# Layer norm: the reciprocal root as one power on GpSimd instead of a bit trick with Newton steps

### What is the reference?

```python
def _layernorm(x, axis=-1, eps=1e-05):
    m = jnp.mean(x, axis=axis, keepdims=True)
    v = jnp.var(x, axis=axis, keepdims=True)
    return (x - m) / jnp.sqrt(v + eps)
...
    x = x + 0.5 * _L0_ffn_ref(_layernorm(x, axis=-1), ...)     # mixture of 64 experts
    x = x + _L0_attn_ref(_layernorm(x, axis=-1), ...)          # linear attention
    x = x + 0.5 * _L0_ffn_ref(_layernorm(x, axis=-1), ...)
    x = x + 0.5 * _L1_ffn_ref(_layernorm(x, axis=-1), ...)     # mixer over heads
    x = x + _L1_attn_ref(_layernorm(x, axis=-1), ...)          # softmax attention
    x = x + 0.5 * _L1_ffn_ref(_layernorm(x, axis=-1), ...)
```

### Which lines change?

`roots` runs on GpSimd alone, as an addition of eps and a power with the exponent -0.5, which a memset puts into a row of `rstd` once. All three kinds of roots go there: tiles 0 to 7, 8 to 13 and 14 to 15 of the norms that follow, and all 16 of the full ones. VectorE waits for `s_scale` ahead of its norms. The norms of tiles 8 to 13 no longer alternate with root steps.

```diff
--- before.py
+++ after.py
@@ -22,8 +22,6 @@
 TILES = TOKENS // P
 CHUNKS = DIM // P
 EPS = 1e-5
-RSQRT_BITS = float(0x5F3759DF)
-NEWTON = 3
 STORES = [(0, 8), (8, 12), (12, 14), (14, TILES)]
 
 
@@ -133,7 +131,7 @@
     xnT = sb("xnT", [P, CHUNKS, TOKENS])
     stats = sb("stats", [P, TILES, 6])
     mv = sb("mv", [P, TILES, 2])
-    rstd = sb("rstd", [P, 4, TILES])
+    rstd = sb("rstd", [P, 3, TILES])
     ident = sb("ident_sb", [P, P])
     ident_bf = sb("ident_bf", [P, P], BF16)
     AREA = 39200
@@ -161,6 +159,7 @@
     followed = {}
     AHEAD = TILES - 2
     s_stats, s_agg, s_scale = sem("ln_stats"), sem("ln_agg"), sem("ln_scale")
+    ln_counts = dict(agg=0, scale=0)
 
     def statistics(lo, hi):
         for t in range(lo, hi):
@@ -172,27 +171,11 @@
             ins = nc.vector.bn_aggr(mv[:, t, :], stats[:, t, :])
         return ins
 
-    def roots(eng, link, lo, hi, between=lambda: None):
-
-        var, r, e1, e2 = (rstd[:, i, lo:hi] for i in range(4))
-
-        def then(ins):
-            between()
-            link(ins)
-
-        then(eng.tensor_scalar(var, mv[:, lo:hi, 1], EPS, None, ALU.add))
-        then(eng.tensor_scalar(r.bitcast(U32), var.bitcast(U32), -0.5, RSQRT_BITS, ALU.mult, ALU.add))
-        for _ in range(NEWTON):
-
-            if eng is nc.vector:
-                then(eng.scalar_tensor_tensor(out=e1, in0=r, scalar=-0.5, in1=r, op0=ALU.mult, op1=ALU.mult))
-                then(eng.tensor_tensor(e2, e1, var, ALU.mult))
-                then(eng.scalar_tensor_tensor(out=r, in0=e2, scalar=1.5, in1=r, op0=ALU.add, op1=ALU.mult))
-                continue
-            then(eng.tensor_tensor(e1, r, r, ALU.mult))
-            then(eng.tensor_tensor(e2, e1, var, ALU.mult))
-            then(eng.tensor_scalar(e1, e2, -0.5, 1.5, ALU.mult, ALU.add))
-            then(eng.tensor_tensor(r, r, e1, ALU.mult))
+    def roots(link, lo, hi):
+
+        var, r, power = (rstd[:, i, lo:hi] for i in range(3))
+        link(nc.gpsimd.tensor_scalar(var, mv[:, lo:hi, 1], EPS, None, ALU.add))
+        return nc.gpsimd.tensor_tensor(r, var, power, ALU.pow)
 
     def layer_norm(s_ready, n_ready, before):
 
@@ -200,6 +183,9 @@
 
         s, base = shared_sems("ln", dict(xn=TILES, tr=TILES // 2, xnT=TILES // 2))
         turn = None if before in (None, "moe") else len(followed)
+        agg_base, scale_base = ln_counts["agg"], ln_counts["scale"]
+        ln_counts["agg"] += 1 if turn is None else AHEAD + 1
+        ln_counts["scale"] += 1 if turn is None else 3
 
         def normed(lo, hi):
             for t in range(lo, hi):
@@ -209,18 +195,22 @@
         def normed_ahead(v, t):
 
             if t >= 12:
-                v.wait_ge(s_scale, 2 * turn + 1)
+                v.wait_ge(s_scale, scale_base + 1)
                 normed(2 * (t - 12), 2 * (t - 11))
 
         if turn is not None:
             followed[before] = (turn, normed_ahead)
 
         def pool(e):
+            link = chains["pool"]
+            if before is None:
+                link(nc.gpsimd.memset(rstd[:, 2, :], -0.5))
             if turn is not None:
-                for i, (lo, hi) in enumerate(((0, 8), (8, AHEAD))):
-                    e.wait_ge(s_agg, turn * AHEAD + hi)
-                    roots(nc.gpsimd, chains["pool"], lo, hi)
-                    nc.gpsimd.memset(rstd[:, 2, lo:lo + 1], 0.0).then_inc(s_scale, 1)
+                for lo, hi in ((0, 8), (8, AHEAD)):
+                    e.wait_ge(s_agg, agg_base + hi)
+                    roots(link, lo, hi).then_inc(s_scale, 1)
+            e.wait_ge(s_agg, agg_base + (1 if turn is None else AHEAD + 1))
+            roots(link, 0 if turn is None else AHEAD, TILES).then_inc(s_scale, 1)
 
         def dve(v):
             link = chains["dve"]
@@ -228,15 +218,10 @@
 
             if turn is not None:
                 link(statistics(TILES - 1, TILES))
-                link(aggregates(AHEAD, TILES))
-                v.wait_ge(s_scale, 2 * turn + 2)
-                left = iter(range(8, AHEAD))
-
-                def norm_one():
-                    t = next(left, None)
-                    if t is not None:
-                        normed(t, t + 1)
-                roots(nc.vector, link, AHEAD, TILES, norm_one)
+                aggregates(AHEAD, TILES).then_inc(s_agg, 1)
+                v.wait_ge(s_scale, scale_base + 2)
+                normed(8, AHEAD)
+                v.wait_ge(s_scale, scale_base + 3)
                 normed(AHEAD, TILES)
                 return
             if before is None:
@@ -244,8 +229,8 @@
                     v.wait_ge(s_x[i], 16)
                     ins = statistics(4 * i, 4 * i + 4)
                 link(ins)
-            link(aggregates(0, TILES))
-            roots(nc.vector, link, 0, TILES)
+            aggregates(0, TILES).then_inc(s_agg, 1)
+            v.wait_ge(s_scale, scale_base + 1)
             normed(0, TILES)
 
         def act(e):
```

### What did one profiled run look like?

One profiled execution on the slowest core, in us unless ns is written; L12 is line 12 of the kernel. 1 busy time (PEld: TensorE's weight loads), 2 busy tenths in 40 slices (PEclk: granted clock), 3 DMA queues, 4 the chain that ended last, 5 costly groups with the idle time before them and its releaser, 6 DMA issues.

```text
span 1481.6 us, 23132 instructions
## 1 busy us (share of the span) xinstructions
PE 1320.2 (89%) x7912; PEld 595.3 (40%) x7912; DVE 1070.7 (72%) x2339; ACT 704.9 (48%) x929; POOL 203.9 (14%) x243
## 2 busy tenths in 40 slices
PE   4999889888986795889999899989998999999967
PEld 3454676744455442633233223322322232222153
DVE  6565642755567676988898788878888888888064
ACT  2212022232202336446666567666666666667932
POOL 0331020125100474520000000000000000000022
PEclk9999999899998896889999999999999999999988
DMA  9598071307950019922244304431442144310011
GB/s 330 179 359 346 1 285 64 103 16 298 372 201 0 2 64 222 180 76 41 43 83 83 58 27 83 83 47 38 83 83 45 40 83 83 48 36 1 0 57 58
DMA packets 65080, 159.16 MB, mean 107 GB/s; under 512 B 13919, under 2 KB 50881, under 8 KB 58561
## 3 DMA queue, kind: packets, MB, share of 16 engines
q1 hardware_dynamic: 63434, 152.45, 37.6%
q0 software_dynamic: 1536, 5.24, 1.2%
HBM read 139.62 MB, written 17.84 MB: 106 GB/s over the span
## 4 chain that ended last, share of the span: by engine, by line
PE 73%; DVE 15%; issue 5%; DMA 2%; ACT 2%; POOL 1%; SPq 0%; DVEq 0%; ACTq 0%; POOLq 0%
PE psum L1413 15%; PE psum L1357 15%; PE psum L1401 13%; PE psum L444 5%; DVE area L1610 4%; PE psum L559 4%; PE psum L460 3%; PE psum L504 3%; PE psum L526 2%; PE psum L843 2%; PE psum L1025 2%; DVE xn L206 1%; PE psum L430 1%; PE psum L265 1%; PE psum L854 1%
## 5 line engine op out<-in xcount | busy, mean ns | idle before, releaser
L1610 DVE TENSOR_REDUCE area<-psum 128x1 f32<-128x512 f32 x1024 | 646.1, 684 | 108.7 <-PE psum L1357 99.1
L1539 ACT ACTIVATE area<-psum 128x1024 f32<-128x1024 f32 x512 | 500.4, 1023 | 236.7 <-PE psum L1401 236.4
L1357 PE MATMUL psum<-area 96*128 96x512 bf16 x1024 | 362.8, 390 | 39.9 <-DVE area L1610 27.5
L1401 PE MATMUL psum<-area 99*128 99x512 bf16 x1024 | 306.7, 382 | 11.3 <-issue 8.3
L1413 PE MATMUL psum<-area 128*32 128x512 f32 x2048 | 272.7, 605 | 1.0 <-ACT area L1539 1.0
L1357 PEld LDWEIGHTS psum<-area 96*128 96x128 bf16 x1024 | 99.0, 97 | 342.6 <-DVE area L1610 248.2
L1401 PEld LDWEIGHTS psum<-area 99*128 99x128 bf16 x1024 | 96.0, 98 | 124.3 <-issue 26.2
L1726 POOL TENSOR_TENSOR area<-area 128x16 f32<-128x16 f32 x16 | 3.6, 224 | 738.1 <-DVE area L1634 738.1
L254 ACT COPY xnT<-psum 128x512 f32<-128x512 f32 x48 | 27.6, 586 | 139.5 <-PE psum L265 139.3
L444 PE MATMUL psum<-xnT,area 128*128 128x512 f32 (+1 forms) x192 | 86.0, 597 | 0.4 <-ACT area L578 0.4
L1413 PEld LDWEIGHTS psum<-area 128*32 128x32 f32 x2048 | 40.3, 108 | 104.0 <-issue 96.1
(11 more groups left out here) (229 smaller groups left out, 1342.3 us busy)
## 6 DMA issues: line engine op xcount, KB each, us to landing
area<-in_expert_rows SPq DMA_DIRECT2D x32, 2176.0 KB, 10.0
area<-k_parts SPq DMA_DIRECT2D x96, 256.0 KB, 9.3
area<-v_ones SPq DMA_DIRECT2D x16, 1024.0 KB, 14.7
area<-q_parts SPq DMA_DIRECT2D x96, 64.0 KB, 2.3
dispatch_table<-xn SPq DMA_DIRECT2D x2, 2048.0 KB, 8.6
area<-in_L_ffn_switch_w SPq DMA_DIRECT2D x16, 256.0 KB, 4.5
v_ones<-area SPq DMA_DIRECT2D x4, 1024.0 KB, 8.9
k_parts<-area SPq DMA_DIRECT2D x8, 384.0 KB, 3.1
```

What stands on the lines that cost most here:

```text
L1357: nc.tensor.matmul(bank[5 + (b + j) % 3], QS[b][0:STACK, h, qt * P:(qt + 1) * P], KS[b][0:STACK, h, kc * BLOCK:(kc + 1) * BLOCK], start=Tr ...
L1401: ins = nc.tensor.matmul(bank[h], KS[b][0:STACK_M, h, kt * P:(kt + 1) * P], QS[b][0:STACK_M, h, :], start=True, stop=True)
L1539: nc.scalar.activation(PT[kt % 2][:, 2 * pair:2 * pair + 2, :], psum[:, 2 * pair * 512:(2 * pair + 2) * 512].rearrange("p (h n) -> p h n", ...
L1610: nc.vector.tensor_reduce(mx[:, j // 4, j % 4:j % 4 + 1], bank[5 + (r + j) % 3], AX_X, ALU.max).then_inc(s["mxd"], 1)
```

### What were the times without the change?

| | |
|---|---|
| median of 3 runs | 1492.65 us (1484.32 to 1493.45) |
| the profiled execution's own time | 1483.81 us |
| its span | 1481.6 us |
| TensorE busy | 1320.2 us, 89% |
| VectorE busy | 1070.7 us, 72% |
| ScalarE busy | 704.9 us, 48% |
| GpSimd busy | 203.9 us, 14% |
| chain that ended last | TensorE 73%, VectorE 15%, issue 5%, DMA 2%, ScalarE 2%, GpSimd 1% |

### What did the forecast say?

Layer norms stand between chained layers with TensorE waiting, so shortening norms shortens the span. 3 us at three full norms plus 11.6 us at following norms, together some 15 us of 1492.65, give 1478 us, range 1468 to 1490.

### Faster or slower?

New time over old: 0.9912, so faster.

| | before | changed |
|---|---|---|
| median | 1490.70 us (1484.32 to 1493.45, 4 runs) | 1475.29 us (1474.09 to 1479.62, 4 runs) |
| ratio | | 0.9912, 95% interval 0.9884 to 0.9941 |
| profiled execution: own time, span | 1483.81, 1481.6 us | 1479.62, 1477.0 us |

Run again on another occasion beside 23 runs of the kernel before (median 1489.14 us), the changed kernel gave 1480.28 us and a ratio of 0.994 (0.9923 to 0.9958). So the gain is 13 us by the first ratio (1490.7 x 0.0088; the two medians lie 15.4 us apart) and 9 us by the second (1489.14 x 0.006); the intervals overlap.

A forecast was written before the change was run, and what follows sets the result against it.

The forecast's parts named there:

- within 1%: Whole kernel: the changed time lies within 1% of the time before, chance 0.45, against 0.44 for faster by over 1%.
- The gain at the following norms: Three norms close behind a layer: eight norms end near 1435.8 instead of 1439.7, 3.9 us, or 3.4 where transposes set pace.
- The wait of 0.9 us behind the first eight columns: One more wait at the norms that follow a layer, counted as 0.9 us of gain beside the three norms' 10.7 us.
- TensorE's transposes: Following norms: four transposes per pair of tiles take about 1 us against 0.8 us of norms, cutting 3.9 us to 3.4.
- the price of the power: GpSimd's power, shown in no row: supposed 0.6 to 1.0 us for 16 columns and 0.5 us for six.
- the three full norms: First norm and the two behind a MoE: hops, addition and power replace 2.30 us on VectorE, saving about 1.0 us each.
- The forecast's way to a slower kernel: A power costs GpSimd say 5 us; full norms lose 3.2 us each, following ones also lose; kernel 1517 us, slower 0.11.

### Why was the prediction right, and which term was not?

The forecast was 1478 us from 1492.65, a gain of 15 us with slightly better odds for "within 1%" than for more. The changed kernel took 1475.29 us; the measured gain is 13 us (ratio 0.9912, 0.9884 to 0.9941), and 9 us in a second comparison (0.994, 0.9923 to 0.9958).

The main cause of the measured gain: at the three norms that follow their layer tile by tile, the reciprocal root was a chain of 14 small linked operations on GpSimd (4.2 us) while VectorE and TensorE waited, and then one of 11 on VectorE that stretched the last norms. As an addition and a power it is over in 1.8 us, and the last two columns' root hides under the norms. From the start of the last statistics to the end of the last norm it took 7.85 to 7.86 us before and 4.00 to 4.01 us now, in each of the three. With the following norms put back alone the kernel took 1493.11 us, slower than before (1.0022, 1.0009 to 1.0035).

Point by point:

- The gain at the following norms was put at 3.9 us of VectorE's time each: measured 3.85. The wait of 0.9 us behind the first eight columns, which the forecast also took away, is gone in the changed kernel's last norm.
- TensorE's transposes were to hold this back to 3.4 us at two of the sites. They didn't: from the last statistics to the next layer's first matmuls 3.8 us were saved ahead of the second MoE (8.71 to 4.94, counted before from the end of the last transposes) and 4.1 us ahead of the softmax attention (9.47 to 5.38). The forecast took the pace of the transposes, 12 in 2.97 us, from a stretch at a granted clock of 0.50, the lower of TensorE's two levels (1.2 GHz), behind 3.75 us of idle time. At these two sites of the changed kernel TensorE had sat idle for 1.23 us, the granted clock was 1.00 (2.4 GHz), and 16 transposes ran in 2.80 us, close behind the norms. Ahead of the second MoE the first matmul now waits 0.33 us for a transfer (`in_pair_starts`), by the profile the last thing to arrive there; a shorter norm alone would gain nothing at that site in this profile.
- The step that failed is the price of the power, taken as 0.6 to 1.0 us for 16 columns and 0.5 us for six. It takes 2.94 and 1.34 us. So each of the three full norms (all 16 tiles at once, with eleven steps on VectorE before), forecast 1.0 us faster, became 1.1 to 1.2 us slower (3.42 to 3.48 us from the end of the aggregates to the first norm, against 2.33). Instead of a gain of 3 us there is a loss of 3.3; with the power at the full norms alone the kernel measured 3.3 us more than before. The forecast's way to a slower kernel supposed a power of 5 us; it takes 0.83 to 2.94 us, less than that at every width. At six columns the wrong price cost little, as the power lies nearly under VectorE's own last statistics and aggregates: a wait of 0.64 us was left.
- The sum with the right price is 3 x 3.85 + 0.9 - 3.3 = 9 us, which is what the second comparison measured and near the low end of the first's interval (8.8 us). That the forecast of 15 lay near the first one's 13 is luck: this one happened to measure more than the six norms contain. The sum leaves out TensorE's clock behind the norms, which gave and took up to 1.8 us at single stretches and nearly cancels over those that were read.

That the gain at the following norms has two parts, GpSimd's shorter chain and VectorE's unstretched norms, is seen with the last two tiles' roots put back between VectorE's norms: 1484.40 us against 1480.28 with the whole change, 4.1 us, where the trace has 3 x 1.47; the intervals of the two (0.9951 to 0.999 and 0.9923 to 0.9958) overlap a little, so the size of the second part rests on the traces. Whether the kernel gains from the full norms' roots left on VectorE and the power at the following norms alone isn't settled by times: that kernel took 1478.08 us against 1480.28, with overlapping intervals (0.9897 to 0.9942 and 0.9923 to 0.9958); the traces show 1.1 us at each site.

### What carries over to other kernels?

A short chain of linked small operations costs its links, about 0.28 us a step on GpSimd (at 6 and 8 columns) and 0.20 to 0.21 us on VectorE (at 2 and 16) here; one operation in its place pays off when its own price grows slowly with the width. This one's does not: at 6 columns it beat 14 GpSimd steps by 2.5 us, at 16 it lost to 11 VectorE steps by 1.1 us. So price a replacement at each site with that site's width and the engine that it replaces, and expect one edit to gain at one and lose at another. And read it from the stretch between the last input and the end of the work that needed the roots, not from the sum of the waits, which rose here from 10.2 to 12.2 us. A pace read from a row holds at that row's granted clock: the transposes behind a shorter wait ran at twice the clock at two of three sites.

### What did the runs show of the hardware?

The power on GpSimd, by its number of columns (groups of instructions of the changed kernel: busy us, mean ns of one, idle before):

```profile
L178 POOL TENSOR_TENSOR rstd<-rstd 128x16 f32<-128x16 f32 x3 | 8.8, 2938 | 0.2
...
L178 POOL TENSOR_TENSOR rstd<-rstd 128x8 f32<-128x8 f32 x3 | 5.0, 1666 | 0.2
L178 POOL TENSOR_TENSOR rstd<-rstd 128x6 f32<-128x6 f32 x3 | 4.0, 1344 | 0.3
...
L178 POOL TENSOR_TENSOR rstd<-rstd 128x2 f32<-128x2 f32 x3 | 2.5, 834 | 0.2
```

That is 0.83 us for two columns and about 0.15 us for each further one (2.94 - 0.83 over 14), while the multiplications of the kernel before took 0.20 us at six as at eight columns. The Trainium skill, GPSIMD Engine Reference, section 3.1, counts about 2.6 cycles per element for a two-input elementwise operation on GpSimd. By the clock used in the same section, 1.2 GHz, 16 columns would be an estimate of 35 ns of such work; the power's 16 columns, at 0.15 us each 2.4 us, take some 70 times that, so a power can't be priced by the rate of an addition, though both are the same kind of instruction. The multiplications of this case, 0.20 us at either width, are too short to show that rate. The Trainium skill, Perfetto Trace Analysis, GPSIMD Engine Instruction, warns that their spans are unreliable and should be read start to start. Here this one holds: the power's 2.93 us from 13.05 end 0.03 us before the norm that waited for it.

The same kernel's executions spread by more than the effects at one site: the changed one from 1474.37 to 1485.41 us. Two of its profiles differ by 4.6 us, of which a single 12 KB transfer of row maxima in the softmax attention, near 631 us, is 3.6 (10.77 against 7.14 us), behind loads that fill the DMA engines. And TensorE's granted clock differs at the same work. In the changed kernel (window, busy times of PE, PEld, DVE, ACT and POOL, then PEclk, the DMA share and GB/s) these are the first MoE's shared expert, the second MoE's router, the mixer, a following norm's transposes and the softmax attention's first matmuls:

```profile
38.40:56.60 18.20, 18.20 (x42) 7.58 (x41) 12.91 (x24) 4.29 (x8) 5.07 (x4) 0.95 0.51 181
289.80:297.30 7.50, 7.48 (x65) 7.44 (x66) 1.81 (x12) 1.46 (x5) 0.00 (x0) 1.00 1.02 353
488.90:493.60 4.70, 4.70 (x24) 3.65 (x32) 2.03 (x7) 2.12 (x2) 3.82 (x2) 0.79 0.00 0
515.70:518.60 2.90, 2.67 (x16) 1.65 (x16) 2.24 (x7) 1.77 (x4) 1.26 (x2) 1.00 0.00 0
519.30:523.00 3.70, 3.69 (x9) 1.79 (x10) 0.00 (x0) 0.00 (x0) 2.22 (x1) 1.00 0.00 0
```

and in the kernel before (of the transposes the first 12):

```profile
36.80:54.00 17.20, 17.20 (x41) 7.18 (x41) 13.88 (x25) 4.30 (x9) 5.07 (x4) 1.00 0.57 198
289.70:298.70 9.00, 9.00 (x66) 9.00 (x66) 1.82 (x12) 1.71 (x4) 0.00 (x0) 0.81 0.70 235
488.00:491.80 3.80, 3.80 (x31) 2.96 (x32) 2.03 (x7) 2.12 (x2) 3.80 (x2) 1.00 0.00 0
516.40:519.50 3.10, 2.97 (x12) 2.08 (x12) 2.92 (x16) 1.21 (x3) 0.00 (x0) 0.50 0.01 3
521.60:527.10 5.50, 5.50 (x9) 2.48 (x10) 0.00 (x0) 0.00 (x0) 1.96 (x1) 0.66 0.00 0
```

The router's matmuls behind the second MoE's norm took 7.43 us at full clock (2.4 GHz) where they had taken 8.97 at a mean of 0.81, after TensorE's idle stretch ahead of them had become shorter; the shared expert's first 40 matmuls took 18.18 us at 0.95 against 17.17 at 1.00, and the mixer's first 16 took 4.66 at 0.79 against 3.71 at 1.00. In a second profile of the changed kernel the shared expert's 40 were at 17.17 again.

One of these stretches goes with the edit in all six profiles. The router's matmuls took 8.97 us in the kernel before and with the following norms put back, and 7.30 to 7.43 us in the others, where the power stands at the following norms; in the changed kernel the next 48 matmuls gave 1.3 us of it back (1.97 + 17.63 us against 1.10 + 17.17). The softmax attention's first eight matmuls don't go with it: 5.50 us before, 3.67 in both profiles of the changed kernel, but 3.67 also with the following norms put back, 5.54 with the full norms put back, and 6.62 with the last two tiles' roots put back. And at the last norm, behind the same 1.23 us of idle time as at the two other following norms, the changed kernel's 16 transposes took 3.59 us at a mean of 0.60, so the idle stretch just ahead doesn't decide alone. What does was not isolated. Over the matmuls read so (the shared expert's first 48 of each MoE, the second router, the softmax attention's first eight, and the first 16 of each mixer) the changed kernel's two profiles come to 1.2 us more and 0.3 us less than the one before.
